# Four blocks' mean squares stacked in 32-row strips, one logarithm and one root for the four, and a new order of the first chunk's tasks

**Profiler page.** The page is one execution under the profiler, slowest core; times in us unless marked ns, Lnnn a source line. Parts: engine busy times, 40 slices in busy tenths (PEclk is TensorE's granted clock), DMA queues, the critical chain, the costliest instruction groups (busy, mean ns, idle before and its releaser), DMA issues.

```text
span 349.9 us, 5700 instructions
## 1 busy us (share of the span) xinstructions
PE 330.7 (95%) x2093; PEld 135.6 (39%) x2093; DVE 214.9 (61%) x449; ACT 302.9 (87%) x360; POOL 29.9 (9%) x48
## 2 busy tenths in 40 slices
PE   8999999999899999998999999999999999999993
PEld 3432223222332354432332444434323543356782
DVE  2998988768437736312558447345477366187865
ACT  3799999899999988889999899998999899978241
POOL 5022211103010000000100000012000000020002
PEclk9999999999999999999999999999999999999998
DMA  6918936334503030021130300304030200010002
GB/s 201 342 68 310 291 141 215 134 107 173 176 2 107 4 107 0 22 87 56 53 89 19 107 3 2 107 1 139 0 109 25 83 0 3 0 31 2 0 2 63
DMA packets 14847, 29.56 MB, mean 84 GB/s; under 512 B 2704, under 2 KB 7200, under 8 KB 14816
## 3 DMA queue, kind: packets, MB, share of 16 engines
q1 hardware_dynamic: 11104, 17.02, 16.3%
q0 software_dynamic: 3280, 11.82, 9.4%
q10 hardware_dynamic: 432, 0.33, 0.3%
HBM read 17.65 MB, written 9.44 MB: 77 GB/s over the span
## 4 chain that ended last, share of the span: by engine, by line
issue 46%; PE 34%; ACT 8%; DVE 7%; DMA 3%; POOL 1%; ACTq 0%; POOLq 0%; DVEq 0%
PE ps L609 10%; ACT probs L1059 7%; PE ps L595 5%; PE ps L814 4%; PE ps L655 4%; PE ps L559 2%; DMA mean<-in_means 1%; PE ps L646 1%; PE ps L882 1%; PE ps L773 1%; DMA out_y<-rope 1%; POOL rs L528 1%; DVE ffn L1328 1%; PE ps L571 1%; DVE rope L1296 1%
## 5 line engine op out<-in xcount | busy, mean ns | idle before, releaser
L1059 ACT ACTIVATE probs<-ps 128x1024 f32<-128x1024 f32 x256 | 242.7, 1039 | 17.7 <-PE ps L595 16.3
L609 PE MATMUL ps<-probs,va 128*9 128x512 f32 x896 | 112.4, 594 | 3.1 <-ACT probs L1059 2.5
L595 PE MATMUL ps<-qa,ka 32*128 32x512 f32 x512 | 73.8, 494 | 2.7 <-ACT probs L1059 1.9
L595 PEld LDWEIGHTS ps<-qa,ka 32*128 32x128 f32 x512 | 30.3, 181 | 95.0 <-ACT probs L1059 53.0
L655 PE MATMUL ps<-g_hi,w_hi 128*128 128x512 f32 x88 | 37.3, 424 | 2.3 <-DVE ffn L1328 1.8
L1328 DVE TENSOR_SCALAR ffn<-ps,col 128x512 f32<-128x512 f32 x24 | 18.0, 750 | 31.8 <-PE ps L655 22.1
L655 PE MATMUL ps<-g_lo,w_hi 128*128 128x512 f32 x88 | 34.6, 393 | 0.0
L609 PEld LDWEIGHTS ps<-probs,va 128*9 128x9 f32 x896 | 15.8, 89 | 47.8 <-issue 26.2
L528 POOL TENSOR_TENSOR rs<-ve,mhalf 128x4 f32<-128x4 f32 x5 | 5.1, 1019 | 215.1 <-DVE ve L1291 215.1
L655 PEld LDWEIGHTS ps<-g_hi,w_hi 128*128 128x128 f32 x88 | 16.5, 187 | 16.3 <-issue 7.0
L1265 DVE STREAM_TRANSPOSE o_tok<-ps 128x512 f32<-128x512 f32 x15 | 10.7, 714 | 15.6 <-PE ps L609 15.6
(11 more groups left out here) (181 smaller groups left out, 370.8 us busy)
## 6 DMA issues: line engine op xcount, KB each, us to landing
ka<-k_scr SPq DMA_DIRECT2D x56, 128.0 KB, 2.7
k_scr<-parts POOLq DMA_DIRECT2D x8, 512.0 KB, 4.0
q_scr<-parts POOLq DMA_DIRECT2D x8, 512.0 KB, 4.4
qa<-q_scr SPq DMA_DIRECT2D x56, 64.0 KB, 2.3
va<-v_all SPq DMA_DIRECT2D x14, 144.0 KB, 2.1
ffn<-in_h POOLq DMA_DIRECT2D x1, 1024.0 KB, 9.1
h_raw<-in_h POOLq DMA_DIRECT2D x1, 1024.0 KB, 8.7
xT<-in_x_t SPq DMA_DIRECT2D x3, 256.0 KB, 6.2
```

Of the source, the lines that this page charges most:

```text
L595: mm = pe.matmul(s_tile(u)[:, i, :], ka[rows, slot, kt * P:(kt + 1) * P], qa[rows, slot, :], start=True, stop=not shifted)
L609: mm = pe.matmul(ps[32 * h:32 * h + VW, O_BANK, :], v, probs[:, step % 4, h, :], start=(kt == 0), stop=(kt == KT - 1))
L1059: nc.scalar.activation(probs[:, step % 4, 2 * pair:2 * pair + 2, :], s_tile(u), ACT.Exp).then_inc(exp_done, 1)
```

**Starting point.**

| what | value |
|---|---|
| time, median of 3 runs | 351.08 us (351.02 to 351.33) |
| the profiled execution: its time, its span | 351.63 us, 349.9 us |
| TensorE matmuls busy | 330.7 us (95%) |
| ScalarE busy | 302.9 us (87%) |
| VectorE busy | 214.9 us (61%) |
| exponentials L1059, 256 of 128x1024 | 242.7 us, 1039 ns each |
| first exponential of the first chunk, its last | from 19.15 us to 87.9 us |
| 40 to 60 us: TensorE, ScalarE, VectorE busy | 20.00, 19.29, 17.58 us |
| 60 to 80 us: TensorE, ScalarE, VectorE busy | 19.16, 18.60, 14.75 us |
| a load of key rows on the sync queue, from issue to landing | 2.7 us (median) |

**Task.**

```python
def _rmsnorm(x, scale):                      # over the 8 features of one head
    var = jnp.mean(jnp.square(x.astype(jnp.float32)), axis=-1, keepdims=True)
    return (x * jax.lax.rsqrt(var + EPS) * scale).astype(x.dtype)
...
q, k = _rmsnorm(q, q_scale), _rmsnorm(k, k_scale)
q, k = _apply_rope(q, k)                     # x * cos + rot(x) * sin
logits = jnp.einsum('bqhd,bkhd->bhqk', q * HEAD_DIM ** (-0.5), k)
out = jnp.einsum('bhqk,bkhd->bqhd', softmax(logits), v)
x = _layernorm(x + out @ w_proj + b_proj)
h = silu(lin(x, w1)) * lin(x, w2)
h = gelu(lin(gelu(lin(h, h1)), h2))
x = _layernorm(x + lin(h, w3))
```

**Change tried.** Block 0 of the five keeps its own mean and root. The mean squares of blocks 1 to 4 are four matmuls with 32 columns of the matrix of eighths (every fourth one, so that a head has two equal rows), each into its own strip of 32 partitions of the shared bank, as one task `vars`; one logarithm and one exponential turn the bank into roots. The sync queue stores the tile to DRAM and reads it back four times, each head's row copied to 8 partitions. The squares, and the rotated halves, of all blocks are kept meanwhile in tiles that are free by then. VectorE's multiplications by the root and the row splits of blocks 1 to 4 come at the end of the first chunk. The slots of the tasks are laid anew, and in most of the steps in which a task lies the values matmuls run one step later.

```diff
-MIX_FIRST = 19
+MIX_FIRST = 16
-VALUES_UP_TO = {1: 0, 2: 1, 3: 2}
+VALUES_UP_TO = {1: 0, 2: 1, 3: 2, 4: 3, 5: 4, 8: 7, 9: 8, 10: 9, 12: 11, 14: 13, 17: 16, 19: 18, 22: 21, 23: 22, 24: 23, 25: 24, 26: 25, 28: 27, 29: 28, 30: 29}
-TASKS = (("v", 1), ("proj", 0), ("swap", 0), ("var", 0),
-         ("proj", 1), ("swap", 1), ("var", 1),
-         ("proj", 2), ("swap", 2), ("var", 2), ("v", 2),
-         ("proj", 3), ("swap", 3), ("var", 3),
-         ("proj", 4), ("swap", 4), ("var", 4), ("v", 3), ("flag", 0))
-TASK_SLOTS = (7, 10, 18, 22, 23, 26, 30, 31, 34, 38, 40, 42, 46, 48, 50, 54, 56, 59, 62)
-FIRST_V_PAIR, V_PAIR = 1, 7
-SQUARE_PAIRS = (11, 23, 31, 43, 51)
-RINV_PAIRS = (22, 30, 38, 49, 57)
+TASKS = (("v", 1), ("proj", 0), ("swap", 0), ("var", 0), ("proj", 1),
+         ("swap", 1), ("proj", 2), ("swap", 2), ("v", 2), ("proj", 3),
+         ("swap", 3), ("proj", 4), ("swap", 4), ("vars", 0), ("v", 3),
+         ("flag", 0))
+TASK_SLOTS = (5, 8, 16, 19, 20, 24, 29, 32, 34, 38, 41, 44, 47, 49, 51, 56)
+FIRST_V_PAIR, V_PAIR = 1, 6
+SQUARE_PAIRS = (13, 20, 29, 39, 44)
+ROOT_PAIR, ROOTS_PAIR = 19, 49
+STACKED = len(LATE) - 1
...
+        stacked = held[2]
...
+            def spread_roots():
+
+                sp.wait_ge(rinv_done, 6)
+                sp.dma_start(r_scr, stacked).then_inc(roots_out, 16)
+                sp.wait_ge(roots_out, 16)
+                for n in range(STACKED):
+                    rows = r_scr[32 * n:32 * (n + 1)].rearrange("(b two) t -> b two t", two=2)[:, 0:1, :]
+                    sp.dma_start(late_square_of(n + 1), rows.to_broadcast([P // HD, HD, CH])).then_inc(roots_in[n], 16)
...
                 load_group(1, 0)
+                spread_roots()
                 for g in range(1, NG):
                     load_group(1, g)
...
                 elif kind == "var":
                     pe.wait_ge(late_sq, i + 1)
-                    mm = variance(bank, late_sets[i % 2][0])
+                    mm = variance(bank, late_square_of(i))
+                elif kind == "vars":
+                    pe.wait_ge(late_sq, len(LATE))
+                    for n in range(STACKED):
+                        mm = pe.matmul(bank[32 * n:32 * (n + 1), :], mean8[:, 0:P:P // 32], late_square_of(n + 1), start=True, stop=True)
...
-                if u in RINV_PAIRS:
-                    late_inverse_root(RINV_PAIRS.index(u))
+                if u == ROOT_PAIR:
+                    late_inverse_root("var", late_square_of(0))
+                if u == ROOTS_PAIR:
+                    late_inverse_root("vars", stacked)
...
             def late_rows(n):
...
-                dve.wait_ge(rinv_done, 5 + n)
-                link(nc.vector.tensor_tensor(h, h, a, ALU.mult), 0)
+                if n:
+                    dve.wait_ge(roots_in[n - 1], 16)
+                else:
+                    dve.wait_ge(rinv_done, 5)
+                link(nc.vector.tensor_tensor(h, h, late_square_of(n), ALU.mult), 0)
                 rows_parts(3 + n, t, 1 - of, h)
...
                 nc.vector.tensor_reduce(ve[:, 0:1], w_max[:, 0:4], AX.X, ALU.max).then_inc(w_split, 1)
-                late_rows(3)
-                late_sum(4)
-                late_rows(4)
-                late_v(3)
+                late_rows(1)
                 mixed(0)
...
                 nc.vector.tensor_copy(flags_i[:, 1:2], flags[:, 2:3]).then_inc(lo_flag, 1)
                 dve.nop().then_inc(mix_free, 1)
+                late_rows(2)
+                late_rows(3)
+                late_rows(4)
```

More of the change, by code:

```diff
@@ L159, in build @@
         k_scr = nc.dram_tensor("k_scr", [HEADS * QROWS, TOK], F32).ap()
+        r_scr = nc.dram_tensor("r_scr", [P, CH], F32).ap()
         m_scr = nc.dram_tensor("m_scr", [MPARTS, HEADS, TOK], BF16).ap()
@@ L222, in build, with late_square_of, late_head_of @@
         late_sets = (held[5:8], held[2:5])
+        stacked = held[2]
+        def late_square_of(n):
+            return (late_sets[0][0], xT[:, CH:2 * CH], h2_raw[:, 0:CH], late_sets[0][0], late_sets[0][1])[n]
+        def late_head_of(n):
+            return (late_sets[0][1], xT[:, 0:CH], *(h2_raw[:, i * CH:(i + 1) * CH] for i in range(1, HM)))[n]
         MT = HG * TILES
@@ L259, in build @@
         rot_done = sem("rot_done")
+        roots_out = sem("stacked_roots_stored")
+        roots_in = [sem(f"roots_in{n}") for n in range(1, len(LATE))]
         direct = sem("direct_rows_written")
@@ L265, in build @@
         h1_taken = sem("h1_stage_taken")
+        h2_taken = sem("h2_stage_taken")
         aug_in = [sem("aug_in0"), sem("aug_in1")]
@@ L1040, in late_square, with late_inverse_root @@
                 act.wait_ge(mix_ready, TASKS.index(("proj", n)) + 1)
[L1041 to L1048, removed]
+                if n == 2:
+                    act.wait_ge(h2_taken, 1)
+                if n >= 3:
+                    act.wait_ge(parts_done, PARTS * 4)
+                nc.scalar.activation(late_square_of(n), ps[:, MIX_BANK, :], ACT.Square).then_inc(late_sq, 1)
+            def late_inverse_root(kind, dst):
+                at = TASKS.index((kind, 0))
                 act.wait_ge(mix_ready, at + 1)
@@ L1411, in late_products @@
             def late_products(n):
-                h = late_sets[n % 2][1]
                 mixed(0)
@@ L1416, in late_products @@
                 dve.wait_ge(late_sq, n + 1)
-                turned_by(mix_bank, of, t, h).then_inc(mix_free, 1)
+                turned_by(mix_bank, of, t, late_head_of(n)).then_inc(mix_free, 1)
             def late_swap(n):
@@ L1422, in late_swap @@
                 k = mixed(0)
-                use[0] += 1
+                use[0] += TASKS[use[0]][0] in ("var", "vars")
                 turned_by(mix_bank, of + QS, t, late_sets[n % 2][2]).then_inc(mix_free, 1)
@@ L1427, in late_sum @@
             def late_sum(n):
-                h, rot = late_sets[n % 2][1:]
-                link(nc.vector.tensor_tensor(h, h, rot, ALU.add), 0)
+                h = late_head_of(n)
+                link(nc.vector.tensor_tensor(h, h, late_sets[n % 2][2], ALU.add), 0)
             def late_rows(n):
-                a, h = late_sets[n % 2][:2]
+                h = late_head_of(n)
                 t, of = LATE[n]
-                dve.wait_ge(rinv_done, 5 + n)
-                link(nc.vector.tensor_tensor(h, h, a, ALU.mult), 0)
+                if n:
[3 more added lines that the diff above has]
+                link(nc.vector.tensor_tensor(h, h, late_square_of(n), ALU.mult), 0)
                 rows_parts(3 + n, t, 1 - of, h)
@@ L1472, in first_chunk @@
                 late_products(0)
-                turn_group(0)
-                late_swap(0)
                 dve.wait_ge(in_h1, 16)
                 split_half(h1_raw, H1, 0)
+                late_swap(0)
+                late_sum(0)
+                turn_group(0)
                 split_half(h1_raw, H1, 1).then_inc(h1_taken, 1)
@@ L1480, in first_chunk @@
                 late_products(1)
+                late_swap(1)
                 dve.wait_ge(in_res, 64)
                 link(nc.vector.tensor_tensor(xb[:], xb[:], bias_b[:, None, :].to_broadcast([P, NCH * TILES, P]), ALU.add), 0)
-                late_swap(1)
-                late_sum(0)
+                split_half(h2_raw, H2, 1).then_inc(h2_taken, 1)
+                dve.wait_ge(h2_taken, 1)
+                late_products(2)
                 late_rows(0)
-                link(split_half(h2_raw, H2, 1), 0)
-                late_products(2)
+                late_swap(2)
                 turn_group(1)
-                late_swap(2)
+                dve.wait_ge(in_w123, 48)
+                split_weights(w_raw[:, 0:2 * HID], W1, 2 * HID)
+                late_v(2)
                 late_sum(1)
-                late_rows(1)
+                late_products(3)
                 dve.wait_ge(h1_taken, 1)
                 largest_low(0, H1, HM * HID)
+                late_swap(3)
+                link(split_weights(w_raw[:, 2 * HID:2 * HID + HM * P], W3, HM * P), 0)
                 late_sum(2)
[L1495 to L1503, removed]
                 late_products(4)
@@ L1506, in first_chunk @@
                 late_swap(4)
+                largest_low(1, H2, HM * HID)
+                turn_group(2)
                 largest_low(2, W1, 2 * HID)
+                late_v(3)
                 link(largest_low(3, W3, HM * P), 0)
+                late_sum(4)
                 nc.vector.tensor_reduce(ve[:, 0:1], w_max[:, 0:4], AX.X, ALU.max).then_inc(w_split, 1)
-                late_rows(3)
-                late_sum(4)
-                late_rows(4)
-                late_v(3)
+                late_rows(1)
                 mixed(0)
```

**Estimate beforehand.** The first chunk was taken as bound by TensorE and ScalarE almost equally; the shorter saving, TensorE's 3.2 us, plus a tenth or two from new slots, with later chunks shifting whole, gave 347.7 us, range 346.7 to 349.6 us.

**After the run.** Run time stayed within half a per cent, up by 0.49%.

The changed kernel takes 352.36 us (median of 11 executions, 351.71 to 355.09) against 351.19 us before (11 executions, 350.85 to 351.6). The ratio is 1.0049, with a 95% interval of 1.0033 to 1.0065: half a per cent slower. The executions lie in two groups, six at 351.71 to 352.36 us and five at 353.54 to 355.09 us, and the median lies in the lower one, so the ratio of the two medians is only 1.0033. The profiled execution is the fastest (351.71 us, span 350.0 us).

The account below looks back on a forecast made before the run.

Parts of the forecast that it names:

- The first chunk is bound by TensorE and ScalarE together, and both lose over 3 us.: First chunk: both engines bind almost equally; ScalarE loses 3.75 us of logarithms and exponentials, TensorE 3.2 us of mean matmuls.
- the shorter of the two savings: First chunk: TensorE's 3.2 us, less than ScalarE's 3.75 us, should carry the chunk's end.
- the 1.0 us taken from the values matmuls: TensorE, first chunk: four strip matmuls together, priced like a step's four values matmuls, which take 0.98 us.
- a tenth or two: First chunk: small extra gain expected from the new task slots, beside the 3.2 us.
- A store and a load at 2.7 us each bring the rows by 76 us.: DMA queue, end of first chunk: stacked root done near 70.5 us, then store and load deliver the rows by 76 us.
- Four row steps and the flag then take about 8 us, and the transpose just fits.: VectorE, end of first chunk: row steps of about 1.9 us end near 84 us, before the transpose at about 86.4 us.
- The later chunks shift as a whole.: Later chunks: they need the late rows only long after, so they should move as a whole.
- The strongest way to the other side, near 353 us if the roots land 8 us late.: Seam to chunk 1: roots behind other transfers delay transpose by more than 3.2 us saved; near 353 us, slower chance 0.08.

**Why the prediction was wrong.**

The prediction was 347.7 us, faster with a chance of 0.86; measured were 352.36 us, a slowdown of 0.49% (0.33 to 0.65%). The main cause is the delivery of the stacked roots through DRAM: with the store and the four loads left out (the four blocks multiplied by the stacked tile as it stands) and nothing moved, the kernel took 348.69 us against 351.39 us before (ratio 0.9934, 0.9913 to 0.9956). Their late landing gives the whole gain back at the seam of the first two chunks, and a little more. Four profiles, each of one execution, part the sum, from the first exponential to the first gate of the feed-forward net in chunk 1: 90.3 us before, 87.5 us without the delivery, 89.8 us with the delivery and idle matmuls in TensorE's pause, which kept its clock up, and 91.4 us with the change as it is. So 2.8 us were gained, the wait took back 2.3 us, and the lower clock behind it, 1.6 us more, turned the gain into a loss.

- *The first chunk is bound by TensorE and ScalarE together, and both lose over 3 us.* The gain came, near its size; that both engines had to lose work was not tested apart. The chunk's exponentials took 72.1 us before and 69.3 us after, a gain of 2.8 us where 3.2 us were forecast, the shorter of the two savings. The four strip matmuls took 0.86 us together, near the 1.0 us taken from the values matmuls. The new slots, which were to add a tenth or two, brought a TensorE wait of 1.26 us ahead of the first swapped projection.
- *A store and a load at 2.7 us each bring the rows by 76 us.* This is the step that failed. The root was done at 71.1 us, 0.6 us later than forecast, and the transfers took 2.3 and 3.3 us, close to the forecast. Left out were the nine loads for chunk 1's first group, which stand ahead on the same queue and become ready in the same instant: their issues held the queue from 71.2 to 75.3 us. The rows landed at 80.9 us. In the kernel before, the same nine issues ran from 71.8 to 75.9 us, so the term could have been read from its trace (the sync queue's timeline: the four loads of key rows and, after four of query rows, the last one):

```profile
71.82 1.72 SPq L402 DMA_DIRECT2D ka<-k_scr  x4
...
75.44 0.50 SPq L417 DMA_DIRECT2D va<-v_all  x1
```

- *Four row steps and the flag then take about 8 us, and the transpose just fits.* The 8.0 us were right (80.93 to 88.93 us). The sum left 2.4 us between the end of the row steps, at 84 us, and the transpose, at 86.4 us. The rows came 4.9 us late, which is more than that: the transpose began at 88.93 us, 2.5 us behind the forecast, and TensorE paused for 2.76 us.
- *The later chunks shift as a whole.* This was right: from that first gate to the end of the span it is 243.8 us before and after.
- *The strongest way to the other side, near 353 us if the roots land 8 us late.* It was the right mechanism with too small a chance (0.08 for slower) and too low a price. They landed 4.9 us late, which by the prediction's own sum gives about 350.2 us (347.7 and 2.5 us more, an estimate); the time was 352.4 us. The gain was 0.4 us smaller than forecast, and the price left out is TensorE's clock: behind the pause of 2.76 us the granted clock was 0.57 from 90 to 94 us, and with idle matmuls in the pause the stretch from the first exponential to the first gate was 89.8 us instead of 91.4.

That the place in the queue and the traffic both count is seen in two runs. With the roots ahead of the nine loads the rows landed at 77.5 us, but the last of the nine loads landed 7.3 us after its issue, in a stretch where the row stores ran beside it and the DMA engines were fully busy, and the time was 353.41 us. With the delivery on GpSimd's idle queue the time was 350.62 us (ratio 0.9967, 0.9940 to 0.9994; a second build with the same order of work 350.48 us, ratio 0.9942), with the rows 7.8 us behind the root instead of 9.8. The forecast had 5.4 us for this. So the place in the queue costs about 2 of the 4.4 us that were missing; most of the rest is that the store and the load, beside the nine loads, took 3.4 and 3.9 us instead of 2.7 each. The Trainium skill's page "DMA: Bandwidth & Descriptors", section "Issuing engines are not separate DMA queues", says that transfers started by different engines share the same 16 DMA engines, and that a second issuing engine saves only the time of issuing. The traces agree on the sharing (the store took 3.4 us to land beside the nine loads, 2.3 us behind them); the time of issuing was 4.1 us here, more than the store behind it.

A second, smaller part is the spread of the executions. Five of eleven took 353.5 to 355.1 us, and in four of these the mean granted clock was 0.984 or 0.985, where the six lower ones had 0.989 to 0.994. One place where the clock falls is TensorE's wait of 1.26 us at 33 us, ahead of the first swapped projection, new with the slots. It stands in seven profiles, that of the changed kernel and those of six edits that leave it as it is. In three of them the granted clock behind it was down to 0.50 and the first chunk's exponentials took 70.8 or 70.9 us; in the four others, the changed kernel's own among them, it held at 1.00 and they took 69.3 us. So a fall costs 1.5 us there.

With five idle matmuls in that gap and nothing moved, the kernel took 352.63 us (352.15 to 353.87, ratio 1.0031, 1.0019 to 1.0042), and none of its seven executions had a mean clock under 0.989. That fits a share of this gap in the 0.49%, but does not show it: the two intervals overlap, the executions are few, and the one profiled there lost its time at the seam. Nor does every fall need this gap: the kernel before, which lacks it, has five of 74 executions at 353.5 to 353.8 us, with a mean clock of 0.987. Where the clock falls in the higher executions of the changed kernel stays open, as none of them was profiled.

**What to carry to other kernels.**

Sharing a computation and spreading its result through DRAM adds a wait whose length is set by what else is on the queue and on the DMA engines in that moment: read the issues of the kernel before around the planned time, not the landing time of one transfer. Where the sum says that a consumer just fits, price the case that it doesn't, with the pause of TensorE and the slower matmuls behind it. Work that is held back until one delivery also bunches what follows it, here 4 MB of stores, which then meet the next loads.

**What the runs showed of the hardware that was not expected.**

- A pause of TensorE of 1.25 us at 33 us was followed by the 1.2 GHz level (a granted clock of 0.50) in three profiles and not in four others with the same order of TensorE's instructions up to there: the same projection took 1.12 us in one and 2.02 us in another. In both of these TensorE had run for 8.5 us since its last wait, of 0.21 us (23.3 to 31.8 us in the one that held, 23.9 to 32.4 us in the one that fell).
- At the seam two pauses of 0.86 and 0.72 us left the clock at 1.00, and 0.86 and 0.87 us in an execution with the same order of instructions were followed by 0.50 for about 6 us.
- Four float32 matmuls of 32 columns by 512 into four strips of 32 partitions took 0.86 us together, less than one into 128 partitions (1.05 us).
